# Turning the last level's corner with VectorE in a triangular inverse, and a first chunk that goes pass by pass

## The diff under test

Two things. The last level takes its left-hand block straight from `Z`: VectorE fills the one quarter that `Z` still lacks there after level 4 with a transpose of a 32-row piece in SBUF, and `l_turn`, `l_z_top`, the tile `top_Z` and the semaphore `zr_ready` are gone. And in a feed-forward with split parts and no router (the dense layer alone), the first chunk's products go pass by pass over both halves, each pass waiting for its own parts, with the 8 blank multiplications ahead of it left out and the common wait for `x_lo` as well.

```diff
--- before.py
+++ after.py
@@ -466,6 +466,22 @@
             def make_gu(j):
                 if j >= GUS:
                     pe.wait_ge(made, j - GUS + 1)
+                if split and not router and j == 0:
+                    for n, (a, b) in enumerate(PASSES):
+                        if n == 0:
+                            pe.wait_ge(x_hi, 1)
+                            pe.wait_ge(gu_hi, 1)
+                        if n == 1:
+                            pe.wait_ge(x_lo, 1)
+                        if n == 2:
+                            pe.wait_ge(gu_lo, 1)
+                        for g in range(2):
+                            for k in range(KC):
+                                last = pe.matmul(gu[:, 0, g, :], part_of(0, a)[:, g * KC + k], x_part[b][:, k, :],
+                                                 start=n == 0 and g == 0 and k == 0, stop=n == len(PASSES) - 1 and k == KC - 1,
+                                                 skip_group_check=True)
+                    last.then_inc(gu_ready, 1)
+                    return
                 if split:
                     pe.wait_ge(gu_lo, j + 1)
                     products = [(part_of(j, a), x_part[b]) for a, b in PASSES]
@@ -511,9 +527,9 @@
                         last = pe.matmul(logits[:, n, :], core.xT[:, k, n * P:(n + 1) * P], w_router[:, k, :],
                                          start=k == 0, stop=k == KC - 1)
                 last.then_inc(logits_ready, 1)
-            if warm:
-                core.keep_busy(pe, idle, 4 if router else 8)
-            if split:
+            if warm and router:
+                core.keep_busy(pe, idle, 4)
+            if split and router:
                 pe.wait_ge(x_lo, 1)
             for j in range(EARLY):
                 make_gu(j)
@@ -1502,7 +1518,6 @@
     two = lambda name, shape: [sb(f"{name}{e}", shape) for e in range(2)]
     AT, PT, ZT = three("AT", [P, NV, P]), three("PT", [P, NV, P]), two("ZT", [P, NV, P])
     own_ZT, Z = two("own_ZT", [P, NV, HALF]), two("Z", [P, NV, HALF])
-    top_Z = sb("top_Z", [HALF, NV, HALF])
     X = sb("X", [P, NV, HALF])
     write = sb("write", [P, NV, DV])
     k_tail = two("k_tail", [P, GH, DK])
@@ -1515,7 +1530,7 @@
     names = ("const_in w_in w_hi w_lo wg_hi wg_lo x_hi x_lo wg_in wo_in filled chain proj_ready tap_ready conv0_ready conv_ready tanh_ready act_ready tr_ready "
              "square_ready ve_ready inv_ready val_ready unit_ready back_ready qT_ready kT_ready gate_ready gtanh_ready "
              "gate_done table_ready late_ready decay_ready kk_ready kq_ready AT_ready PT_ready x_ready xs_ready "
-             "y_ready zt_ready zr_ready z_ready topz_ready top_ready diag_ready reset zt0_ready zv_ready k_tail_ready write0_ready s_ready state_ready ks_ready "
+             "y_ready zt_ready z_ready topz_ready top_ready diag_ready reset zt0_ready zv_ready k_tail_ready write0_ready s_ready state_ready ks_ready "
              "rest_ready zrest_ready write1_ready o_ready o_sb osq_ready ove_ready oinv_ready "
              "gated_ready yt_ready yt_sb out_ready out_added").split()
     s = {n: st.sem(n) for n in names}
@@ -1704,20 +1719,13 @@
                                          start=True, stop=True)
                 last.then_inc(s["y_ready"], 1)
 
-        def l_turn(g):
-            for q in range(2):
-                pe.wait_ge(s["zt_ready"], lower(g, LAST - 1, q))
-                for n in half(q):
-                    last = pe.transpose(halves(q)[low_rows, n % GH, :], own_ZT[g % 2][low_rows, n, :], core.ident[low_rows, low_rows])
-                last.then_inc(s["zr_ready"], 1)
-
         def l_x_top(g):
             if g == NG - 1:
                 core.keep_busy(pe, A[:, 0], 4)
             for q in range(2):
                 pe.wait_ge(s["topz_ready"], top(g, q))
                 for n in half(q):
-                    last = pe.matmul(halves(q)[high_rows, n % GH, :], AT[g % 3][low_rows, n, high_rows], top_Z[:, n, :],
+                    last = pe.matmul(halves(q)[high_rows, n % GH, :], AT[g % 3][low_rows, n, high_rows], Z[g % 2][low_rows, n, :],
                                      start=True, stop=True)
                 last.then_inc(s["x_ready"], 1)
 
@@ -1847,8 +1855,6 @@
                     a_back(i + 1)
                 if lv == 4 and a_too:
                     a_kk(i + 1)
-                if l_too and lv == LAST - 1:
-                    l_turn(i)
             if i == NG - 1:
                 t_zv(i)
             if i + 2 < NG:
@@ -1923,12 +1929,6 @@
                 act.wait_ge(s["x_ready"], level(g, lv, q))
                 act.copy(pairs(X[:, four(q), :], m, 0), packed(quarters(q), m)).then_inc(s["xs_ready"], 1)
 
-        def l_z_top(g):
-
-            for q in range(2):
-                act.wait_ge(s["zr_ready"], top(g, q))
-                act.copy(top_Z[:, four(q), :], halves(q)[low_rows]).then_inc(s["topz_ready"], 1)
-
         def l_x_top(g):
 
             for q in range(2):
@@ -1969,8 +1969,6 @@
 
         def one_round(i, l_too, t_too, a_too):
             for lv in range(NL):
-                if l_too and lv == LAST:
-                    l_z_top(i)
                 if a_too:
                     if lv == 0 and i + 1:
                         p_tap(i + 1, 0)
@@ -2170,9 +2168,12 @@
                 dve.wait_ge(s["y_ready"], level(g, lv, q))
                 dve.copy_predicated(pairs(own[:, four(q), :], m, 1), packed(mask_of(1 + lv, GH), m),
                                     packed(quarters(q), m)).then_inc(s["zt_ready"], 1)
+                dve.wait_ge(s["zt_ready"], lower(g, lv, q))
                 if lv < LAST - 1:
-                    dve.wait_ge(s["zt_ready"], lower(g, lv, q))
                     dve.transpose(Z[g % 2][:, four(q), :], own[:, four(q), :]).then_inc(s["z_ready"], 1)
+                else:
+                    dve.transpose(Z[g % 2][HALF // 2:HALF, four(q), 0:HALF // 2],
+                                  own[0:HALF // 2, four(q), HALF // 2:HALF]).then_inc(s["topz_ready"], 1)
 
         def t_write0(g):
             at("zv_ready", g)
```

## The program it belongs to

```python
def step(S, inp):
    qt, kt, vt, gt, bt = inp
    S = S * jnp.exp(gt)[..., None, None]
    mem = jnp.einsum('bhk,bhkv->bhv', kt, S)
    delta = (vt - mem) * bt[..., None]
    S = S + jnp.einsum('bhk,bhv->bhkv', kt, delta)
    o = jnp.einsum('bhk,bhkv->bhv', qt * scale, S)
    return (S, o)
...
h = silu(x @ W1) * (x @ W3);  y = x + h @ W2      # INTER = 704, D = 256
```

## The kernel as it stood

| | |
|---|---|
| Median of 3 runs | 833.16 us (830.81 to 833.53) |
| The profiled execution: its own time | 833.09 us |
| Its span on the slowest core | 831.0 us |
| Spans of the 8 cores | 822.8 to 831.0 us |
| TensorE busy (multiplications) | 767.6 us, 92% of the span |
| VectorE busy | 543.5 us, 65% |
| ScalarE busy | 364.8 us, 44% |
| Blank multiplications (L98) | 162.0 us of TensorE |

### One profiled run, no edit

The page is one execution under the profiler, slowest core; times in us unless marked ns, Lnnn a source line. Parts: engine busy times, 40 slices in busy tenths (PEclk is TensorE's granted clock), DMA queues, the critical chain, the costliest instruction groups (busy, mean ns, idle before and its releaser), DMA issues. The chain is left out here.

```text
span 831.0 us, 18468 instructions; the slowest of 8 cores (822.8 to 831.0 us)
## 1 busy us (share of the span) xinstructions
PE 767.6 (92%) x7448; PEld 622.3 (75%) x7496; DVE 543.5 (65%) x1334; ACT 364.8 (44%) x806; POOL 112.9 (14%) x98
## 2 busy tenths in 40 slices
PE   8988997889999999999999998879889999979997
PEld 4868994566888888888888865644469999847685
DVE  3758995867686868686777543555368888756433
ACT  3627662343544444444444331522146667545221
POOL 1000001552232323231312000000000000010000
PEclk9999999999999999999999999999999999999999
DMA  1017643011010101010100000320146665210593
GB/s 48 2 42 173 169 108 78 26 56 60 2 59 21 59 21 60 20 60 21 61 20 2 21 2 20 114 63 0 32 153 173 191 187 178 73 54 1 136 257 105
DMA packets 54558, 60.83 MB, mean 73 GB/s; under 512 B 8533, under 2 KB 43978, under 8 KB 54346
## 3 DMA queue, kind: packets, MB, share of 16 engines
q1 hardware_dynamic: 54474, 59.66, 24.9%
HBM read 59.51 MB, written 0.13 MB: 72 GB/s over the span
## 5 line engine op out<-in xcount | busy, mean ns | idle before, releaser
L98 PE MATMUL psum<-blank 128*128 128x512 bf16 x626 | 162.0, 393 | 26.0 <-DVE b_ve L226 9.9
L98 PEld LDWEIGHTS psum<-blank 128*128 128x128 bf16 x668 | 60.9, 101 | 94.0 <-issue 25.2
L269 POOL TENSOR_TENSOR b_rstd<-b_ve,minus_half 128x2 f32<-128x2 f32 (+1 forms) x14 | 9.5, 679 | 412.8 <-DVE b_ve L226 412.8
L480 PE MATMUL psum<-m_x_h,m_w_h 128*128 128x256 f32 x308 | 63.0, 286 | 1.1 <-DVE m_w_l L571 1.1
L480 PE MATMUL psum<-m_x_l,m_w_h 128*128 128x256 f32 x308 | 62.0, 283 | 0.0
L480 PE MATMUL psum<-m_x_h,m_w_l 128*128 128x256 f32 x308 | 62.0, 283 | 0.0
L2099 DVE SCALAR_TENSOR_TENSOR dh_conv<-psum,dh_w,dh_conv 128x255 f32<-128x255 f32 (+2 forms) x144 | 59.3, 472 | 3.9 <-ACT dh_conv L1886 3.3
L555 ACT ACTIVATE m_silu<-psum 128x256 f32<-128x256 f32 (+1 forms) x104 | 36.2, 355 | 39.5 <-PE psum L480 39.3
L480 PEld LDWEIGHTS psum<-m_x_h,m_w_h 128*128 128x128 f32 x308 | 48.0, 192 | 2.3 <-DVE m_x_l L639 1.2
L498 PE MATMUL psum<-m_w_h 128*128 128x256 f32 (+1 forms) x170 | 45.3, 296 | 3.8 <-DVE m_w_l L657 3.3
L480 PEld LDWEIGHTS psum<-m_x_l,m_w_h 128*128 128x128 f32 x308 | 48.0, 192 | 0.0
(11 more groups left out here) (428 smaller groups left out, 1755.9 us busy)
## 6 DMA issues: line engine op xcount, KB each, us to landing
m_w<-in_ffn SPq DMA_DIRECT2D x50, 384.0 KB, 3.2
m_w_all<-in_ffn SPq DMA_DIRECT2D x50, 256.0 KB, 4.7
dh_w<-in_w_head SPq DMA_DIRECT2D x8, 780.0 KB, 5.5
m_w_down<-in_ffn SPq DMA_DIRECT2D x38, 128.0 KB, 4.3
dh_w_gate<-in_w_gatehead SPq DMA_DIRECT2D x8, 384.0 KB, 6.0
dh_w_out<-in_w_ohead SPq DMA_DIRECT2D x8, 384.0 KB, 3.1
df_w<-in_ffn SPq DMA_DIRECT2D x6, 384.0 KB, 8.2
m_w_down<-in_ffn SPq DMA_DIRECT2D x32, 64.0 KB, 4.0
```

Source lines behind the costliest of these rows:

```text
L98: pe.matmul(bank, self.blank[:, 0:P], self.blank[:], start=True, stop=True)
L269: pool.tensor_tensor(rstd[:, 0, :], ve[:, 0, :], core.minus_half[:, 0:nt], ALU.pow).then_inc(pow_out, 1)
L480: last = pe.matmul(gu[:, j % GUS, g, :], a[:, g * KC + k], b[:, k, :], start=n == 0 and k == 0, stop=n == len(products) - 1 and k == KC - 1)
```

## A guess before measuring

The prediction took TensorE's single program to set the pace where the change acts; 6.7 us from the turn and 1.2 us from the dense layer made 7.9 us, cut to 7.4 us, giving 825.8 us, range 823.2 to 829.0 us.

## Measured

The kernel now needs 0.76% less time.

The changed kernel took 826.5 us (median of 6 runs, 825.28 to 843.5) against 833.35 us for the kernel before in the same comparison; the ratio is 0.9924, 95% interval 0.99 to 0.9948. By the ratio that is 6.3 us less (4.3 to 8.3 by the interval), by the medians 6.85 us. The ratio is formed without the run of 843.5 us, in which two cores of one die ran at a lower granted clock (0.94).

What follows compares the result with a forecast made beforehand.

Steps and rivals of the forecast that it cites:

- The seven middle rounds: End of each middle round in the delta layer: without turn and copy the product follows directly, 7 x 0.86 = 6.0 us less.
- a later wait that absorbs a part: Shifts lost again at later waits: a little kept back, so 7.4 us was said in place of the 7.9 us sum.
- The last round: Delta layer's last round, where four blank multiplications hide a part of the wait: 0.65 us less, about the turn itself.
- VectorE's new transposes cost nothing: Two small transposes fall into the 2.44 us VectorE stands idle before the next `AT`: nothing expected on the path.
- The dense layer: 1.2 us less: Dense layer's start: without eight blank multiplications, ScalarE's function table limits the silu in place of TensorE's product, 1.2 us less.
- The way to the other side: Dense chunks: TensorE's clock fails to rise, 13 us added, 6.7 us saved, about 839 us; slower by over 0.3%: 0.04.
- The turn's 6.7 us: Delta layer: the middle rounds' 6.0 us and the last round's 0.65 us, together 6.7 us less.

## Looking back

### Why the prediction was right, and where it was not

**Main cause.** The kernel became 6.3 us faster by the ratio 0.9924 (medians 833.35 and 826.5 us) because eight 64 x 64 transposes by TensorE (turns) a round and the wait for ScalarE's copies of them left TensorE's queue, in a layer where TensorE sets the pace. The stretch from the delta layer's first product with `Z` to its last output projection fell from 333.8 to 327.4 us on every core, within 0.1 us; with the turn's move alone it was 327.4 us, with the dense part alone 333.8 us. Put back into TensorE's queue with nobody reading or awaiting them, the turns cost 4.6 of these 6.4 us; the other 1.8 us were the wait for ScalarE's copy. With that copy put back alone, fed by VectorE's transpose, the stretch stayed at 327.4 us.

**The seven middle rounds: 0.86 us each, the time from the turn's start to that of the last level's product, 6.0 us in all.** Measured 5.7 us. The step was right in six rounds, which gained 0.82 to 0.88 us: the last level's product now starts where the turn had started, right behind the product ahead of it, and all that follows on TensorE moved up with it. From the last level's product to the next projection the two traces agree within 0.02 us. In the second round only 0.54 us were left, since TensorE waited at an inner level for a transpose by VectorE (0.15 us at its products, 0.33 us of the round). This is a later wait that absorbs a part, for which the prediction had kept 0.5 us back in all; that it falls in this one round was not foreseen, and in the kernel with further transposes on VectorE it did not appear.

**The last round: 0.65 us, about the turn itself.** Measured 0.7 us, and for the reason given: with the turns back in the queue and no copy this round took as long as before, and the 0.42 us that TensorE stands idle before the last level are there before and after.

**VectorE's new transposes cost nothing.** Right. They took 0.30 us each and were done 1.4 us before they were needed. With 0.9 us of further transposes a round in the same place the stretch was not longer (326.9 to 327.1 us). The Trainium skill, "VectorE: DVE Perf Modes", section "The three transpose paths", says that VectorE turns only blocks of 32 x 32, into SBUF, where TensorE's transpose goes to PSUM. The trace agrees with what this means here: two small transposes of 0.30 us each land in `Z`, where TensorE's turns of 0.63 us needed two copies of 0.37 us by ScalarE before they could be used.

**The dense layer: 1.2 us less. This term failed.** The prediction took it from one core's profile, on which the silu came 1.17 us after ScalarE had its table and was waiting for TensorE. Measured: the mean stretch from the delta layer's last projection to the dense layer's last product went from 24.26 to 23.95 us, 0.3 us. The stretch alone does not prove that gain, since the transfers move it as much: with the old feed-forward and the new turn it was 23.78 us, with the new feed-forward and the old turn 24.04 us. Counted from the table's start it shows: 13.7 us on the mean of both profiles with the old feed-forward (13.4 to 15.0 us), 13.4 us on all 16 cores with the new one. On 6 of 8 cores of the kernel before the silu already followed the table at once, and TensorE's earlier start found no use. On these cores the start is set by ScalarE: it casts three chunks of weights, each after its transfer, and loads the table only then. The stretch was the table's start plus 13.4 us on all of these cores, and the table's start lay anywhere from 8.7 to 11.6 us after the delta layer, as the transfers came. TensorE's start counts where they come early: with the table at 8.7 us the stretch was 23.1 us on three cores with the old feed-forward, and 22.1 us on two with the new one. The profiled core had the longest wait of all (1.17 us, against 0.55 us on one other core and none on six) for a reason that its trace shows. The norm's weights landed 5.3 us after their issue there (2.0 to 2.8 us on cores 0 and 1), TensorE stood idle for 2.09 us, and its granted clock fell in the blank multiplications behind that. The windows' table of the kernel before (us, then busy us of PE, PEld, DVE, ACT and POOL, granted clock, DMA share, GB/s), core 2 and then core 0, each while its blank multiplications ran:

```profile
526.70:530.60 3.90, 3.90 (x12) 1.45 (x13) 2.66 (x4) 3.02 (x5) 0.00 (x0) 0.60 0.88 338
```

```profile
524.50:526.60 2.10, 2.10 (x11) 0.92 (x11) 1.29 (x2) 1.23 (x3) 0.00 (x0) 1.00 0.99 279
```

Twelve blank multiplications took 4.44 us on core 2 and 2.75 us on core 0: mostly at 1.2 GHz in the one case, at 2.4 GHz in the other. The core that the profile showed was the one on which the eight blank multiplications cost the most.

**The way to the other side: a clock that stays low in the dense layer, about 839 us.** In the changed kernel's own profile it did not come about. Where TensorE started the first chunk early, its products ran at the same pace as before (four of 256 columns in 0.64 to 0.71 us at its start, each pair in 0.40 us after that), and the layer from the first silu to its last product took 12.0 us, as on most cores before. In another run with the new feed-forward, the one with further transposes on VectorE, the clock did stay low on one core, at a small part of the price. The norm's weights landed there 6.4 us after their issue, TensorE stood idle for 3.24 us, and its first products ran at the lower level (core 1; the windows' columns as above):

```profile
520.89 1.87 PE L98 MATMUL psum<-blank 128*128 128x512 bf16 x4 [3.24 <-PEq L121]
522.19 1.42 PE L480 MATMUL psum<-df_x_h,df_w_h 128*128 128x256 f32 x4
```

```profile
520.00:526.60 6.60, 5.71 (x23) 4.83 (x24) 3.42 (x6) 5.71 (x12) 0.00 (x0) 0.50 0.56 201
526.70:535.00 8.30, 8.30 (x71) 8.30 (x71) 6.04 (x12) 5.12 (x11) 0.00 (x0) 1.00 0.01 2
```

Four products took 1.42 us in place of 0.71, and behind the table's start the layer took 14.6 us in place of 13.4. The granted clock was at its upper level (1.00, 2.4 GHz) again from about 526.7 us, so that 1.2 us were lost on this core and not 13. On one core of the run with the turns back in the queue unread the granted clock fell in the same place and cost 0.1 us. So the mechanism exists behind late weights, and its price was small because the clock rose early in the layer.

**The total.** 7.9 us were added up, 7.4 forecast, 6.3 measured by the ratio, with an interval of 4.3 to 8.3. The turn's 6.7 us measured 6.4, and of the dense term's 1.2 us about 0.3 us came (on the mean of the cores). The whole time is too noisy to show the rest.

### What to carry to other kernels

Where one engine's queue has work back to back, an instruction taken out of it can count nearly in full (6.4 of 6.7 us here), and in this case a hop over another engine cost something only where it hung on an instruction of that queue; ask of each step whether an engine with idle time at that moment can do it from data that it already holds. A small saving at the start of a layer has to be checked on several cores before it is priced: the slowest core of one profile can be one of the few on which that wait exists. For a change of 6 us under a spread of several us, a stretch between two fixed instructions, taken on all cores, tells more than the total.

### What the runs showed of the hardware

- The size of a VectorE transpose mattered little for its time: 32 x 128 took 0.30 us, 128 x 256, eight times as many numbers, 0.445 us.
- A function table costs what its load lasts: the load took 1.28 us, and the first silu started 1.40 us after the load's start, behind a 128 x 1 activation, on 50 of the 56 cores of seven profiles, and up to 1.27 us later on the other six, where TensorE's products came later. The Trainium skill, "ScalarE: Activation LUTs", section "What ACT_TABLE_LOAD costs", gives 1283 ns for the load, which the trace shows as well, and 1380 ns of draining on top, 2.66 us for each switch. No such 1.38 us stand in these rows; here the measurement decides.
- The loads at the dense layer's start, the norm's weights and six of the layer's own, landed at times that let its table start 8.7 to 12.4 us after the delta layer, from core to core and run to run. This spread of 3.6 us is larger than half of the whole gain.
